# First-layer statistics of 24 chunks aggregated inside stage 1, eps added among the moments, and high parts made on other engines

### Which function is being tuned?

```python
A_norm = A + eye(128);  A_hat = A_norm * dinv[:, None] * dinv[None, :]
agg = einsum('nm,bmd->bnd', A_hat, x)              # x is 128 x 128 x 128
h   = relu(batchnorm(agg.reshape(-1, 128) @ W1.T + b1, g1, be1))   # 256 channels
out = batchnorm(h @ W2.T + b2, g2, be2)            # 128 channels
# batchnorm: (x - mean) * rsqrt(var + 1e-5) * gamma + beta, over all 16,384 rows
x = layernorm(x + out)
x = layernorm(x + gnn_lstm(x))                     # two mixing layers, then LSTMs over windows of 1 to 4
```

### Which lines change?

- The statistics of chunks 0 to 23 of each half are aggregated once within stage 1, after the aggregate's low parts of chunks 27 (half 0) and 29 (half 1), and enter the last aggregation as one entry. That one goes over 3 + 8 x 6 = 51 elements in place of 32 x 6 = 192.
- eps is added to that entry's count times variance, for both norms; `bn_var` and its instruction go, and GpSimd takes the variance where the aggregation leaves it.
- Of x's high parts from chunk 4 on, GpSimd makes 19 in place of 9, ScalarE 9 in place of 14, VectorE none in place of 5.
- W2's high part and its scaled rows are made by ScalarE, in chunks 16 and 22, in place of VectorE in 16 and 22; W2's low part stays on VectorE (chunk 19), and the scaled biases with `gate_bias` move from chunk 25 to 24.

```diff
--- before.py
+++ after.py
@@ -28,6 +28,7 @@
 EPS = 1e-5
+EPS_SUM = EPS * B * P
 AGG_SCALE = 16.0
 W_SCALE = 16.0
 HIDDEN_SCALE = AGG_SCALE * W_SCALE
@@ -66,9 +67,11 @@
 EARLY_CHUNKS = 24
-OUTPUT_WEIGHTS_AT = (16, 19, 22, 25)
+EARLY_HIDDEN_AT = (26, 28)
+W2_HIGH_AT, W2_ROWS_AT = 16, 22
+OUTPUT_WEIGHTS_AT = (19, 24)
 SCALED_BY_DVE = ((0, 2), (1, GROUPS - 1))
@@ -233,7 +236,7 @@
 X_HI_FIRST = 4
-X_HI_BY = ("act", "pool", "act", "dve", "act", "pool")
+X_HI_BY = ("pool", "pool", "act")
 def x_hi_by(c):
@@ -320,14 +323,15 @@
         act_warm = sb("act_warm", [P, 1])
-        chan_st = sb("chan_st", [P, HALVES, CHUNKS, 6])
+        chan_st = sb("chan_st", [P, HALVES, EARLY_CHUNKS * 6])
+        chan_late = sb("chan_late", [P, HALVES, 3 + (CHUNKS - EARLY_CHUNKS) * 6])
+        chan_mv = sb("chan_mv", [P, HALVES, 2])
         early_st = sb("early_st", [P, EARLY_CHUNKS * 6])
         late_st = sb("late_st", [P, 3 + (CHUNKS - EARLY_CHUNKS) * 6])
         early_mv = sb("early_mv", [P, 2])
         bn_mv = sb("bn_mv", [P, HALVES + 1, 2])
         bn_mean = sb("bn_mean", [P, HALVES + 1])
         bn_offset = sb("bn_offset", [P, HALVES + 1])
-        bn_var = sb("bn_var", [P, HALVES + 1])
         bn_rstd = sb("bn_rstd", [P, HALVES + 1])
         bn_scale = sb("bn_scale", [P, HALVES + 1])
         bn_shift = sb("bn_shift", [P, HALVES + 1])
@@ -394,12 +398,13 @@
         out_prep, graph_prep = sem("out_prep"), sem("graph_prep")
         agg_summed, agg_hi_done, agg_lo_done = sem("agg_summed"), sem("agg_hi_done"), sem("agg_lo_done")
         chan_summed, chan_stored, chan_stats = sem("chan_summed"), sem("chan_stored"), sem("chan_stats")
-        early_moments_done, early_counted, bn_moments, bn_var_done, bn_mean_done, bn_offset_done, bn_rstd_done, bn_ready = (
-            sem(f"bn_{n}") for n in ("early_moments", "early_counted", "moments", "var_done", "mean_done", "offset_done", "rstd_done", "ready"))
+        early_moments_done, early_counted, bn_moments, early_hidden_counted, bn_mean_done, bn_offset_done, bn_rstd_done, bn_ready = (
+            sem(f"bn_{n}") for n in ("early_moments", "early_counted", "moments", "early_hidden_counted", "mean_done", "offset_done", "rstd_done", "ready"))
         relu_done = [sem(f"relu{h}_done") for h in range(HALVES)]
         relu_scaled, relu_by_dve = sem("relu_scaled"), sem("relu_by_dve")
         relu_hi_done = {engine: sem(f"relu_hi_by_{engine}") for engine in ("act", "dve")}
         relu_lo_done = sem("relu_lo_done")
+        chan_aggregated = sem("chan_aggregated")
         out_summed, out_stats = sem("out_summed"), sem("out_stats")
         z_ready, z_turned = sem("z_ready"), sem("z_turned")
@@ -417,6 +422,13 @@
         def wait(eng, semaphore, count):
             if count > 0:
                 eng.wait_ge(semaphore, count)
+        def channel_statistics(h, c):
+            if c < EARLY_CHUNKS:
+                return chan_st[:, h, c * 6:(c + 1) * 6]
+            start = 3 + (c - EARLY_CHUNKS) * 6
+            return chan_late[:, h, start:start + 6]
         def output_statistics(c):
@@ -575,8 +587,8 @@
             def batch_norm_power(k):
-                pool.wait_ge(bn_var_done, k + 1)
-                nc.gpsimd.tensor_tensor(bn_rstd[:, k:k + 1], bn_var[:, k:k + 1], minus_half[:, 0:1], ALU.pow)\
+                pool.wait_ge(bn_moments, k + 1)
+                nc.gpsimd.tensor_tensor(bn_rstd[:, k:k + 1], bn_mv[:, k, 1:2], minus_half[:, 0:1], ALU.pow)\
                     .then_inc(bn_rstd_done, 1)
             def layer_norm_power(layer, g):
@@ -937,6 +949,14 @@
                 for h in range(HALVES):
                     store_channels(c, h)
                 x_hi(c + X_AHEAD)
+                if c == W2_HIGH_AT:
+                    act.wait_ge(ld_w2, 16)
+                    nc.scalar.activation(w2_16[:, 0, :, :], w2_rows[:], ACT.Copy, scale=W_SCALE).then_inc(out_prep, 1)
+                if c == W2_ROWS_AT:
+                    act.wait_ge(out_prep, 2)
+                    nc.scalar.activation(w2_rows[:, 0, :], w2_rows[:, 0, :], ACT.Copy, scale=W_SCALE)\
+                        .then_inc(out_prep, 1)
             for k, h in RELU_ORDER:
@@ -1078,17 +1098,9 @@
             def output_weights(number):
                 if number == 0:
-                    dve.wait_ge(ld_w2, 16)
-                    nc.vector.tensor_scalar(w2_16[:, 0, :, :], w2_rows[:], W_SCALE, None, ALU.mult)\
-                        .then_inc(out_prep, 1)
-                elif number == 1:
                     dve.wait_ge(out_prep, 1)
                     nc.vector.scalar_tensor_tensor(w2_16[:, 1, :, :], w2_rows[:], W_SCALE, w2_16[:, 0, :, :], ALU.mult,
                                                    ALU.subtract).then_inc(out_prep, 1)
-                elif number == 2:
-                    dve.wait_ge(out_prep, 2)
-                    nc.vector.tensor_scalar(w2_rows[:, 0, :], w2_rows[:, 0, :], W_SCALE, None, ALU.mult)\
-                        .then_inc(out_prep, 1)
                 else:
                     dve.wait_ge(ld_vec, 16)
                     nc.vector.tensor_scalar(b1_scaled[:], vec[:, V_B1:V_B1 + HALVES], HIDDEN_SCALE, None, ALU.mult)\
@@ -1100,6 +1112,17 @@
+            def early_hidden_moments(h):
+                n = EARLY_CHUNKS * BANK
+                dve.wait_ge(chan_stats, HALVES * EARLY_CHUNKS)
+                nc.vector.bn_aggr(chan_mv[:, h, :], chan_st[:, h, :]).then_inc(chan_aggregated, 1)
+                nc.vector.memset(chan_late[:, h, 0:1], float(n)).then_inc(early_hidden_counted, 1)
+                dve.wait_ge(chan_aggregated, h + 1)
+                nc.vector.tensor_copy(chan_late[:, h, 1:2], chan_mv[:, h, 0:1]).then_inc(early_hidden_counted, 1)
+                nc.vector.tensor_scalar(chan_late[:, h, 2:3], chan_mv[:, h, 1:2], float(n),
+                                        EPS_SUM * HIDDEN_SCALE * HIDDEN_SCALE, ALU.mult, ALU.add).then_inc(early_hidden_counted, 1)
             def early_moments():
                 n = EARLY_CHUNKS * BANK
@@ -1107,15 +1130,13 @@
                 nc.vector.memset(late_st[:, 0:1], float(n)).then_inc(early_counted, 1)
                 dve.wait_ge(early_moments_done, 1)
                 nc.vector.tensor_copy(late_st[:, 1:2], early_mv[:, 0:1]).then_inc(early_counted, 1)
-                nc.vector.tensor_scalar(late_st[:, 2:3], early_mv[:, 1:2], float(n), None, ALU.mult)\
-                    .then_inc(early_counted, 1)
-            def batch_moments(k, statistics, scale, bias, gamma):
+                nc.vector.tensor_scalar(late_st[:, 2:3], early_mv[:, 1:2], float(n), EPS_SUM * W_SCALE * W_SCALE, ALU.mult,
+                                        ALU.add).then_inc(early_counted, 1)
+            def batch_moments(k, statistics, bias, gamma):
                 cols = slice(k, k + 1)
                 nc.vector.bn_aggr(bn_mv[:, k, :], statistics).then_inc(bn_moments, 1)
                 dve.wait_ge(bn_moments, k + 1)
-                nc.vector.tensor_scalar(bn_var[:, cols], bn_mv[:, k, 1:2], scale * scale * EPS, None, ALU.add)\
-                    .then_inc(bn_var_done, 1)
                 nc.vector.tensor_tensor(bn_mean[:, cols], bn_mv[:, k, 0:1], bias, ALU.add).then_inc(bn_mean_done, 1)
                 dve.wait_ge(bn_mean_done, k + 1)
@@ -1138,6 +1159,8 @@
                 if c + 1 < CHUNKS:
                     agg_lo(c + 1)
                 x_hi(c + X_AHEAD)
+                if c in EARLY_HIDDEN_AT:
+                    early_hidden_moments(EARLY_HIDDEN_AT.index(c))
                 if c in OUTPUT_WEIGHTS_AT:
                     output_weights(OUTPUT_WEIGHTS_AT.index(c))
                 for h in range(HALVES):
@@ -1148,17 +1171,18 @@
                     else:
                         dve.wait_ge(chan_stored, HALVES * c + h + 1)
                         stored = store[:, h, c * BANK:(c + 1) * BANK]
-                    nc.vector.bn_stats(chan_st[:, h, c, :], stored)\
+                    nc.vector.bn_stats(channel_statistics(h, c), stored)\
                         .then_inc(chan_stats, 1)
                     if c == CHUNKS - 1 and h == 0:
                         dve.wait_ge(out_prep, 6)
+                        dve.wait_ge(early_hidden_counted, 3 * HALVES)
                         dve.wait_ge(chan_stats, HALVES * CHUNKS - 1)
-                        batch_moments(0, chan_st[:, 0, :, :].rearrange("p c s -> p (c s)"), HIDDEN_SCALE, b1_scaled[:, 0:1], V_G1)
+                        batch_moments(0, chan_late[:, 0, :], b1_scaled[:, 0:1], V_G1)
             batch_affine(0, V_G1, V_BE1)
             dve.wait_ge(chan_stats, HALVES * CHUNKS)
-            batch_moments(1, chan_st[:, 1, :, :].rearrange("p c s -> p (c s)"), HIDDEN_SCALE, b1_scaled[:, 1:2], V_G1 + 1)
+            batch_moments(1, chan_late[:, 1, :], b1_scaled[:, 1:2], V_G1 + 1)
             batch_affine(1, V_G1 + 1, V_BE1 + 1)
             def relu_hi(k):
@@ -1228,7 +1252,7 @@
             dve.wait_ge(out_prep, 6)
             dve.wait_ge(out_stats, CHUNKS)
```

(2 more changed lines are left out.)

### Where does the old version spend its time?

The page is one execution under the profiler, slowest core; times in us unless marked ns, Lnnn a source line. Parts: engine busy times, 40 slices in busy tenths (PEclk is TensorE's granted clock), DMA queues, the critical chain, the costliest instruction groups (busy, mean ns, idle before and its releaser), DMA issues.

```text
span 234.3 us, 5082 instructions; the slowest of 8 cores (233.1 to 234.3 us)
## 1 busy us (share of the span) xinstructions
PE 215.7 (92%) x1391; PEld 135.4 (58%) x1391; DVE 185.8 (79%) x416; ACT 181.3 (77%) x314; POOL 60.7 (26%) x77
## 2 busy tenths in 40 slices
PE   6899899999989798999999899999999999999930
PEld 5666566666656333444444487775454767888720
DVE  1599899999999799999998495569785865756782
ACT  2699899999986799999998355278977778677451
POOL 3576676777630100000000069000000000000241
PEclk9999999999999999999999999999999999999995
DMA  5974654579100000000000000000000000000013
GB/s 106 281 199 83 222 161 132 137 135 335 79 3 3 0 0 0 1 1 3 0 0 0 0 1 3 0 3 0 0 6 0 0 3 0 1 4 0 0 46 137
DMA packets 6795, 12.21 MB, mean 52 GB/s; under 512 B 880, under 2 KB 2032, under 8 KB 6640
## 3 DMA queue, kind: packets, MB, share of 16 engines
q1 hardware_dynamic: 6624, 11.82, 18.4%
q10 hardware_dynamic: 144, 0.07, 0.1%
HBM read 10.83 MB, written 1.05 MB: 51 GB/s over the span
## 4 chain that ended last, share of the span: by engine, by line
PE 60%; DVE 13%; issue 10%; ACT 9%; DMA 2%; POOL 2%; DVEq 1%; SPq 0%; ACTq 0%; POOLq 0%
PE ps L690 9%; PE ps L837 9%; PE ps L812 4%; PE ps L803 4%; PE ps L804 4%; PE ps L665 3%; ACT store L920 3%; PE ps L663 3%; PE ps L662 3%; DMA x_ring<-x_nbd 2%; PE ps L699 2%; PE ps L698 2%; PE ps L703 2%; DVE chan_st L1151 2%; PE ps L741 2%
## 5 line engine op out<-in xcount | busy, mean ns | idle before, releaser
L1001 ACT ACTIVATE store<-ps,gate_bias 128x256 f32<-128x256 f32 (+2 forms) x78 | 40.4, 562 | 7.6 <-PE ps L837 3.7
L1151 DVE BATCH_NORM_STATS2 chan_st<-store 128x6 f32<-128x512 f32 x63 | 40.3, 677 | 0.0
L920 ACT ACTIVATE store<-ps 128x512 f32<-128x512 f32 x64 | 36.6, 601 | 3.5 <-DVE chan_st L1151 1.6
L948 ACT ACTIVATE store<-store,bn_shift,bn_scale 128x1024 f32<-128x1024 f32 (+1 forms) x33 | 36.7, 1187 | 1.4 <-DVE bn_shift L1131 1.4
L609 POOL TENSOR_TENSOR half_ring<-x_ring,half_ring 128x512 f16<-128x512 f32 x28 | 32.5, 1168 | 14.3 <-ACT half_ring L925 14.3
L690 PE MATMUL ps<-store,w_rows 128*128 128x512 f32 x64 | 30.6, 599 | 2.2 <-ACT store L948 1.4
L587 POOL TENSOR_TENSOR ln_rstd<-ln_var,minus_half 128x4 f32<-128x4 f32 x8 | 8.2, 1022 | 82.3 <-DVE ln_minus_mean L1252 82.2
L837 PE MATMUL ps<-store,lstm_rows 128*128 128x256 f32 (+2 forms) x96 | 28.3, 438 | 0.0
L665 PE MATMUL ps<-agg,w 128*128 128x512 f16 x64 | 24.2, 379 | 0.7 <-DVE agg L1071 0.6
L804 PE MATMUL ps<-store,lstm 128*128 128x256 f16 (+5 forms) x102 | 24.9, 282 | 0.0
L803 PE MATMUL ps<-store,lstm 128*128 128x256 f16 (+5 forms) x102 | 24.6, 283 | 0.0
(11 more groups left out here) (142 smaller groups left out, 405.7 us busy)
## 6 DMA issues: line engine op xcount, KB each, us to landing
x_ring<-x_nbd SPq DMA_DIRECT2D x28, 256.0 KB, 4.5
rows<-x_nbd SPq DMA_DIRECT2D x4, 256.0 KB, 7.9
lstm_rows<-wih_t SPq DMA_DIRECT2D x1, 1024.0 KB, 9.5
lstm_rows<-whh_t SPq DMA_DIRECT2D x1, 768.0 KB, 10.9
out<-rows SPq DMA_DIRECT2D x3, 256.0 KB, 2.6
w_rows<-w_t SPq DMA_DIRECT2D x2, 128.0 KB, 4.8
out<-rows SPq DMA_DIRECT2D x2, 128.0 KB, 2.6
wg_sb<-wg SPq DMA_DIRECT2D x2, 64.0 KB, 3.7
```

Source lines behind the costliest of these rows:

```text
L920: nc.scalar.activation(store[:, h, c * BANK:(c + 1) * BANK], ps[:, CH_BANKS[c % CH_RING][h], :], ACT.Copy).then_inc(chan_stored, 1)
L948: nc.scalar.activation(hidden, hidden, ACT.Relu, bias=bn_shift[:, h:h + 1], scale=bn_scale[:, h:h + 1])\
L1001: nc.scalar.activation(unit_act(n, gate), ps[:, u.banks[j], 0:u.cols], ACT.Tanh if gate == G else ACT.Sigmoid, bias=gate_bias[:, row:row + ...
L1151: nc.vector.bn_stats(chan_st[:, h, c, :], stored)\
```

### How long did it take before?

| | |
|---|---|
| median of 3 runs | 237.34 us (237.28 to 237.5) |
| the profiled execution | 236.13 us, span 234.3 us (cores 233.1 to 234.3) |
| TensorE (PE) busy | 215.7 us, 92% |
| VectorE (DVE) busy | 185.8 us, 79% |
| ScalarE (ACT) busy | 181.3 us, 77% |
| GpSimd (POOL) busy | 60.7 us, 26% |
| granted TensorE clock, cores | 0.983 to 0.991 |

### What was expected?

Stage 1 was taken as bound by TensorE first and VectorE at its end. The terms +0.7 - 0.4 - 0.4 - 0.2 gave -0.3 us, or 237.0 us, range 235.9 to 238.2.

### Did it help?

About level: a run takes 0.39% more time than it did.

| | kernel before | kernel after |
|---|---|---|
| median | 237.09 us (20 runs) | 237.83 us (20 runs) |
| ratio after/before | | 1.0039, 95% interval 1.0023 to 1.0055 |
| span of the profiled execution's slowest core | 234.3 us | 235.9 us |
| TensorE / VectorE / ScalarE / GpSimd busy | 215.7 / 185.8 / 181.3 / 60.7 us | 217.8 / 184.2 / 180.4 / 65.1 us |

The change makes the kernel slower by 0.39%, some 0.9 us of 237. The comparison leaves disturbed executions out, such as one of 269.3 us of the kernel before.

What follows compares the result with a forecast made beforehand.

Steps and rivals of the forecast that it cites:

- early aggregation in stage 1: VectorE, late stage 1: two aggregations of 0.81 us, each 1.1 us with three small instructions, 2.2 us in all, paid in full.
- 0.5 us of slack ahead of chunk 24: VectorE, late stage 1: slack it has ahead of chunk 24, about 0.5 us, set against the added aggregations.
- 0.4 us for a copy of x: VectorE, late stage 1: a copy of x, 0.41 us, goes out, set against the added aggregations.
- 0.6 us gained before as TensorE fills its gaps: TensorE, start and 50 to 70 us: what it lacks there comes back in part, an estimated 0.6 us.
- +0.7 us: End of stage 1: the last chunk's statistics come 1.3 us later, less the 0.6 us gained.
- The 0.9 us between chunks 24 and 31: VectorE, late stage 1: a copy of x, 0.41 us, and about 0.5 us of slack go out.
- What is put at VectorE's end is paid in full: VectorE, late stage 1: hardly a gap from gate_bias on, so the added 2.2 us count in full.
- Half 0: First norm: gains only some 0.4 us, as its bn_scale stands behind half 1's statistics, which wait for ScalarE's two stores.
- Half 1: First norm: gains 1.2 us, which lets VectorE feed TensorE sooner in the output's first blocks.
- the 0.4 us that this was to save in the first blocks: First blocks of the output: VectorE feeds TensorE sooner through half 1's gain, about 0.4 us more saved.
- Second norm: Second norm: loses its bn_var, saving 0.2 us.

### Why was the prediction wrong?

The prediction was 237.0 us, a gain of 0.3, inside a range of 235.9 to 238.2; measured was 237.83 us, in that range, but a loss of 0.39%, about 0.9 us.

**The main cause is the early aggregation in stage 1.** Two blocks of 1.05 us (0.8 us of aggregation and three small instructions) go into VectorE's program, behind the low parts of chunks 27 and 29. From the low part of chunk 25 to the last one VectorE has no gap over 0.1 us, so each of them sets the next low part 2.83 us behind the last in place of 1.78. With the aggregations and the eps that goes with them alone, and no copies moved, the last chunk's low part came at 74.06 us in place of 71.98, and the kernel took 0.63% more (0.35 to 0.90). The prediction had this: it forecast 2.2 us, and 2.08 were measured.

**The step that failed is the one set against it: 0.5 us of slack ahead of chunk 24 and 0.4 us for a copy of x, and 0.6 us gained before as TensorE fills its gaps.** These 1.5 us were to bring the end of stage 1 to +0.7 us; it came at +2.4. With the copies and W2's parts moved alone the last low part came not sooner but 0.43 us later (72.41 to 71.98 us), and the time was 1.0018 (0.9999 to 1.0037) of the one before.

- The 0.6 us were lost at the start. GpSimd's copy of chunk 4, waiting for its data, stood ahead of the low part of chunk 2: on core 3 that came at 11.64 us in place of 10.25, and chunk 6 came 1.28 us later (median of the cores). TensorE's faster pace behind it made up for 1.0 us of that by chunk 24. With chunks 4 and 5 left to ScalarE, and the pattern of copies shifted by two chunks with it, chunk 24 came at 57.24 us, 0.57 sooner than in the kernel before, which is the size of the forecast gain. The last low part came 1.09 us sooner than in the changed kernel, and that kernel took 1.0005 (0.9982 to 1.0028) of the one before. The prediction looked at GpSimd's busy share, where there was room, and not at what stands behind its new work in program order.
- The 0.9 us between chunks 24 and 31 were not there: these take 14.17 us in the kernel before, 14.54 with the moves alone, 16.26 with the aggregation alone and 16.30 with both. On core 3 the copy's place shrinks from 2.12 us between low parts (aggregation alone) to 1.79 (the change), but from chunk 24 to 25 it is 2.24 us in place of 1.80, with VectorE waiting 0.31 us for ScalarE's high part. There VectorE had not been the one to wait for, and being done sooner with chunk 24 gave it nothing to work on.

**"What is put at VectorE's end is paid in full" was right, and another place in stage 1 did not make the kernel faster.** VectorE alone needs 1.78 us a chunk, and with the moves alone chunks 6 to 24 come 1.94 us apart (34.88 us for 18), so its room is some 0.16 us a chunk, an estimate from these two. A block puts the aggregate's low part off and TensorE waits for it: four times, 2.0 us in the changed kernel, against once, 0.6 us, on most cores of the kernel before. TensorE, itself busy 20.00 of 20.00 us from 30 to 50 us, does not make that up. Three runs moved blocks:

- With 16 chunks aggregated, in chunks 16 and 20, the kernel still took 1.0040 (1.0020 to 1.0061) of the one before. The last low part came 1.57 us later than with the moves alone, where the changed kernel has 1.98. The first block, 0.84 us, cost 0.24 us by chunk 20. But VectorE then took 1.17 us in place of 0.42 for W2's low part, beside a GpSimd instruction, and that alone set chunk 21 0.75 us back. So part of a block can hide in the middle of stage 1; what the placement would bring without that collision was not measured.
- With gate_bias made in chunk 12 in place of 24, a block of 1.26 us, chunk 24 came 1.01 us later and the last low part at the same 74.4 us.
- With the first aggregation two chunks earlier as well, the last low part came at 74.28 us. That first block took 1.43 us in place of 1.05, again beside a GpSimd instruction.

A theory that each block could hide in 1.3 us of lead between the high and the low part expected the last low part at 72.9 to 73.8 and at 72.3 to 73.1 us in the last two runs, and fell.

**Half 0: right.** Forecast was a gain of 0.4 us between the last chunk and the first norm's scale, as bn_scale stands behind half 1's statistics, and those behind ScalarE's stores; 0.36 us were measured (2.41 to 2.05).

**Half 1: right in size, wrong in worth.** Its shift came 1.25 us nearer to the last low part (2.41 to 1.16), as forecast with 1.2; the 0.4 us that this was to save in the first blocks are not there. From half 0's shift to the last aggregation of stage 2 all eight kernels take the same 53.1 us, with half 1's shift 2.35 us behind half 0's in two of them and 1.46 to 1.67 in the others. A reason shows in ScalarE's and VectorE's timelines of the kernel after:

```profile
79.79 10.15 ACT L968 ACTIVATE store<-store,bn_shift,bn_scale 128x512 f32<-128x512 f32 x10 [1.08 <-DVE bn_shift L1152]
```

```profile
84.11 0.69 DVE L1205 TENSOR_TENSOR half_ring<-store,half_ring 128x512 f16<-128x512 f32 x1
85.51 0.69 DVE L1196 CAST agg<-store 128x1024 f16<-128x1024 f32 x1 [0.71 <-ACT store L968]
```

ScalarE runs ten relus in a row, 10.15 us, from half 0's shift on, and took the same 10.15 us in the kernel before. VectorE, ready sooner, waits 0.71 us for one of them ahead of its copy at 85.51 us. This copy starts 5.82 us behind half 0's shift, and 5.92 us behind it in the kernel before.

**Second norm: right.** Forecast 0.2 us, measured 0.27 (1.80 to 1.53 us from the aggregation to the shift).

**Not forecast: 0.57 us that came back behind the second norm**, from its shift to VectorE's last instruction (98.33 to 97.76 us). It is not noise of one core: within a kernel the eight cores agree within 0.05 us. It shows in the kernel with the moves alone, in the one with chunks 4 and 5 left to ScalarE and in the one with 16 chunks aggregated (97.7 to 97.8), not in the one with the aggregation alone (98.5), and only for 0.1 us in the two with gate_bias in chunk 12 (98.2), though none changes an instruction there. On core 1 it comes in three places: 0.17 us about 10 us behind the shift, 0.17 about 71 us behind it, and 0.22 at the last layer norm. Its cause stays open. It, half 0's gain and the second norm's turn 2.41 us at the last chunk into the 1.22 us at the end.

The single shares in the measured time are less sure than the marks: the intervals of the runs without the aggregation (1.0018), without the late start (1.0005) and of the change itself (1.0039) overlap. What they bear out together with the marks is that the aggregations cost the most, 2.1 us at the last low part, and the late start next, 1.1 us by a run that also shifted the pattern of copies.

### What carries over to other kernels?

Where two engines each work nearly without a gap and feed one another chunk by chunk, moving work out of the tail into the loop buys little: here 0.36 us ahead of the norm for 2.1 us inside the loop. Before giving an engine with a low busy share more work, look at what stands behind it in that engine's program and when its data lands, in the first chunks above all. Look too at which GpSimd instruction a small VectorE one lies beside: the same block took 1.05 or 1.43 us by its place. And ask of each thing made ready sooner who takes it up next: half 1's scale came 1.25 us nearer, for a ScalarE that was busy for 10 us.

### What did the runs show of the hardware?

VectorE's addition that makes gate_bias, 16 elements a partition from two operands in SBUF, takes 1.14 us in seven of the eight kernels, while one-element additions take 0.15 us. It ends just as a GpSimd instruction does. From the kernel after, VectorE's and then GpSimd's timeline:

```profile
61.74 1.14 DVE L1110 TENSOR_TENSOR gate_bias<-vec 128x16 f32<-128x16 f32 x1
```

```profile
61.69 1.16 POOL L621 TENSOR_TENSOR half_ring<-rows,half_ring 128x512 f16<-128x512 f32 x1
```

VectorE's ends at 62.88 us, GpSimd's at 62.85. In the kernel with chunks 4 and 5 left to ScalarE, gate_bias took 0.58 us, and the scaled bias ahead of it, 0.19 us elsewhere, took 1.06. GpSimd's and VectorE's instructions on core 3:

```profile
59.34 1.16 POOL L621 TENSOR_TENSOR half_ring<-rows,half_ring 128x512 f16<-128x512 f32 x1
60.45 0.61 POOL L467 CAST half_ring<-rows 128x512 f16<-128x512 f32 x1
```

```profile
59.47 1.06 DVE L1106 TENSOR_SCALAR b_scaled<-vec 128x2 f32<-128x2 f32 x1
60.51 0.58 DVE L1110 TENSOR_TENSOR gate_bias<-vec 128x16 f32<-128x16 f32 x1
```

Both of VectorE's end 0.03 us behind the GpSimd instruction beside them (60.53 and 60.50 us, 61.09 and 61.06), and gate_bias is short where GpSimd's is. In the kernel with 16 chunks aggregated early, W2's low part met the same, on core 3:

```profile
51.81 1.16 POOL L622 TENSOR_TENSOR half_ring<-x_ring,half_ring 128x512 f16<-128x512 f32 x1
52.09 1.17 DVE L1103 SCALAR_TENSOR_TENSOR w<-w_rows,w 128x256 f16<-128x256 f32 x1
```

It took 1.17 us, ending 0.29 us behind GpSimd's instruction; in the changed kernel it took 0.41 to 0.42 us. gate_bias and W2's low part read two tensors from SBUF, the scaled bias one; the aggregate's low part reads one of its two from PSUM, and took 0.67 to 0.69 us with GpSimd busy beside it. The Trainium skill, page "GPSIMD Engine Reference", section Specifications, says that GpSimd shares its SBUF interfaces with VectorE, with contention for VectorE instructions in a 2-port perf mode or with two SBUF inputs; the rows of gate_bias and W2's low part agree with it, and whether the scaled bias ran in such a mode no trace here shows. That VectorE waits until GpSimd's instruction has ended is what the ends suggest, in eight kernels and for two lengths of it, and no run tested it alone.
